# A softmax dispatch phase with its units as straight lists in a new order, and the inverse of the expert sums on ScalarE

## The edit

The phase's `PHI` and the later `YHI`, `YLO` share one array. The per-bank semaphore pairs become one counter each. The inverse of the expert sums is computed by ScalarE as exp(-ln(z)), with a new buffer `zl`, in place of VectorE's reciprocal. The expert maxima are taken per bank (16 experts, 512 columns each) by two VectorE instructions in place of one; the transpose waits for all three. The loops over units become loops over rounds of four units, in which each engine's operations stand as a list; `(i, r, k)` is unit 4i + r, bank k. The numbers of buffers and the arithmetic of everything else stay. In the diff below, four calls of a list stand on one line; helpers that only change their arguments are left out.

```diff
-        YHI = sb(root, "expert_out_high", [P, CH, P], F32R)
-        YLO = sb(root, "expert_out_low", [P, CH, P], F32R)
+        PY = sb(root, "phi_then_expert_out", [P, 2, SLOTS], F32R)
+        PHI = PY
+        YHI, YLO = (PY[:, k, :].rearrange("q (c h) -> q c h", c=CH) for k in range(2))
...
-        PHI = sb(front, "phi_transposed", [P, 2, SLOTS], F32R)
...
-            s_l = sems("p1_logits", 2)
-            s_mx = sem("p1_expert_max")
-            s_mx2 = sem("p1_slot_max")
+            s_l = sem("p1_logits")
+            s_mx = sem("p1_maxima")
             s_tr = sem("p1_max_transposed")
             s_mt = sem("p1_max_transposed_copied")
-            s_s1 = sems("p1_shift_experts", 2)
+            s_zl = sem("p1_expert_sum_log")
...
-                for a in range(UNITS + 3):
-                    u_ok, v_ok, w_ok = a < UNITS, 1 <= a <= UNITS, a >= 3
-                    if u_ok:
-                        logits(a, 0)
-                    if v_ok:
-                        turn_max(a - 1)
-                    if u_ok:
-                        logits(a, 1)
-                    if v_ok:
-                        shift_experts(a - 1)
-                    if w_ok:
-                        x_tilde(a - 3, 0)
-                    if v_ok:
-                        shift_slots(a - 1)
-                    if w_ok:
-                        x_tilde(a - 3, 1)
...
+                for i in range(-1, UNITS // TPB + 2):
+                    shift_slots(i - 1, 1, 1); x_tilde(i - 2, 3, 1); logits(i - 1, 3, 0); turn_max(i - 1, 2)
+                    logits(i - 1, 3, 1); shift_experts(i - 1, 2, 0); shift_experts(i - 1, 2, 1); x_tilde(i - 1, 0, 0)
+                    shift_slots(i - 1, 2, 0); x_tilde(i - 1, 0, 1); shift_slots(i - 1, 2, 1); turn_max(i - 1, 3)
+                    logits(i, 0, 0); shift_experts(i - 1, 3, 0); shift_experts(i - 1, 3, 1); logits(i, 0, 1)
+                    x_tilde(i - 1, 1, 0); shift_slots(i - 1, 3, 0); shift_slots(i - 1, 3, 1); x_tilde(i - 1, 1, 1)
+                    logits(i, 1, 0); turn_max(i, 0); logits(i, 1, 1); shift_experts(i, 0, 0)
+                    shift_experts(i, 0, 1); x_tilde(i - 1, 2, 0); shift_slots(i, 0, 0); x_tilde(i - 1, 2, 1)
+                    shift_slots(i, 0, 1); turn_max(i, 1); logits(i, 2, 0); shift_experts(i, 1, 0)
+                    shift_experts(i, 1, 1); logits(i, 2, 1); x_tilde(i - 1, 3, 0); shift_slots(i, 1, 0)
...
+                def sum_log(i, r):
+                    v = unit(i, r)
+                    if v is not None:
+                        e.wait_ge(s_zd, v + 1)
+                        e.activation(zl[v % 2][:, :], zd[v % 2][:, :], ACT.Ln).then_inc(s_zl)
+
+                def sum_inverse(i, r):
+                    v = unit(i, r)
+                    if v is not None:
+                        e.wait_ge(s_zl, v + 1)
+                        e.activation(rz[v % 2][:, :], zl[v % 2][:, :], ACT.Exp, scale=-1.0).then_inc(s_rz)
...
+                e.preload_act_table_set("natural_log_exp_and_others")
+                for i in range(-1, UNITS // TPB + 2):
+                    max_copied(i - 1, 1); exp_slots(i - 1, 0, 1); sum_log(i - 1, 0); sum_inverse(i - 1, 0)
+                    exp_experts(i - 1, 1, 0); exp_experts(i - 1, 1, 1); exp_slots(i - 1, 1, 0); exp_slots(i - 1, 1, 1)
+                    x_tilde_copied(i - 2, 3); max_copied(i - 1, 2); sum_log(i - 1, 1); exp_experts(i - 1, 2, 0)
+                    shift_kept(i - 1, 1); exp_experts(i - 1, 2, 1); sum_inverse(i - 1, 1); shift_kept(i - 1, 2)
+                    exp_slots(i - 1, 2, 0); max_copied(i - 1, 3); exp_slots(i - 1, 2, 1); sum_log(i - 1, 2)
+                    exp_experts(i - 1, 3, 0); sum_inverse(i - 1, 2); exp_experts(i - 1, 3, 1); exp_slots(i - 1, 3, 0)
+                    exp_slots(i - 1, 3, 1); max_copied(i, 0); shift_kept(i - 1, 3); shift_kept(i, 0)
+                    sum_log(i - 1, 3); exp_experts(i, 0, 0); sum_inverse(i - 1, 3); exp_experts(i, 0, 1)
+                    exp_slots(i, 0, 0)
...
+                def expert_max(i, r, k):
+                    v = unit(i, r)
+                    if v is not None:
+                        e.wait_ge(s_l, 2 * v + k + 1)
+                        e.tensor_reduce(mr[v % 2][:, k * HN // 2:(k + 1) * HN // 2], lg[v % 2][:, bank(k)].rearrange("q (n p) -> q n p", p=NP),
+                                        AX_X, ALU.max).then_inc(s_mx)
+
+                def slot_max(i, r):
+                    v = unit(i, r)
+                    if v is not None:
+                        e.wait_ge(s_l, 2 * (v + 1))
+                        if v >= 2:
+                            e.wait_ge(s_sm, v - 1)
+                        e.tensor_reduce(mr[v % 2][:, HN:G], lg[v % 2][:, :].rearrange("q (n p) -> q p n", p=NP), AX_X,
+                                        ALU.max).then_inc(s_mx)
...
-                for a in range(UNITS + 3):
-                    if a < UNITS:
-                        b = a % 2
-                        e.wait_ge(s_l[0], a + 1)
-                        e.wait_ge(s_l[1], a + 1)
-                        if a >= 2:
-                            e.wait_ge(s_tr, a - 1)
-                            e.wait_ge(s_sm, a - 1)
-                        e.tensor_reduce(mr[b][:, 0:HN], lg[b][:, :].rearrange("q (n p) -> q n p", p=NP), AX_X,
-                                        ALU.max).then_inc(s_mx)
-                        e.tensor_reduce(mr[b][:, HN:G], lg[b][:, :].rearrange("q (n p) -> q p n", p=NP), AX_X,
-                                        ALU.max).then_inc(s_mx2)
-                    if 1 <= a <= UNITS:
-                        v = a - 1
-                        e.wait_ge(s_ed[0], v + 1)
-                        e.wait_ge(s_ed[1], v + 1)
-                        e.tensor_reduce(zd[v % 2][:, :], ed[v % 2][:, :].rearrange("q (n p) -> q n p", p=NP), AX_X,
-                                        ALU.add).then_inc(s_zd)
-                        e.wait_ge(s_zd, v + 1)
+                for i in range(-1, UNITS // TPB + 2):
+                    slot_sums(i - 2); expert_max(i, 2, 0); expert_max(i, 2, 1); slot_max(i, 2)
+                    expert_sum(i, 1); expert_max(i, 3, 0); expert_max(i, 3, 1); slot_max(i, 3)
+                    expert_sum(i, 2); expert_max(i + 1, 0, 0); expert_max(i + 1, 0, 1); slot_max(i + 1, 0)
+                    expert_sum(i, 3); expert_max(i + 1, 1, 0); expert_max(i + 1, 1, 1); slot_max(i + 1, 1)
+                    expert_sum(i + 1, 0)
...
+                for i in range(-1, UNITS // TPB + 2):
+                    half_sum(i - 2, 2); dispatch(i - 2, 2, 0); dispatch(i - 2, 2, 1); half_sum(i - 2, 3)
+                    quarter_sum(i - 2, 2); dispatch(i - 2, 3, 0); quarter_sum(i - 2, 3); dispatch(i - 2, 3, 1)
+                    half_sum(i - 1, 0); dispatch(i - 1, 0, 0); dispatch(i - 1, 0, 1); half_sum(i - 1, 1)
+                    quarter_sum(i - 1, 0); quarter_sum(i - 1, 1); dispatch(i - 1, 1, 0); dispatch(i - 1, 1, 1)
```

More of the change, by code:

```diff
@@ L364, in build @@
             mt = [sb(ph, f"mt{b}", [P, TILE], F32R) for b in range(2)]
-            ed = [sb(ph, f"ed{b}", [P, HS]) for b in range(2)]
+            ed = [sb(ph, f"ed{b}", [P, HS]) for b in range(RD)]
             ec = [ECL[:, :, :, :].rearrange("q r t c -> q (r t c)")[:, b * HS:(b + 1) * HS] for b in range(RE)]
@@ L370, in build @@
             zd = [sb(ph, f"zd{b}", [P, HN]) for b in range(2)]
+            zl = [sb(ph, f"zl{b}", [P, HN]) for b in range(2)]
             rz = [sb(ph, f"rz{b}", [P, HN]) for b in range(2)]
@@ L405, in sync1 @@
-            def sync1(e):
[L406 to L415, removed]
@@ new lines, in unit, with rows, exps_stored @@
+            def unit(i, r):
+                return i * TPB + r if 0 <= i < UNITS // TPB else None
+            def sync1(e):
+                def rows(i, r):
+                    v = unit(i, r)
+                    if v is not None:
+                        if v == 0:
+                            for k in range(4):
+                                e.wait_ge(s_xnd[k], 16)
+                        if v >= RX:
+                            e.wait_ge(s_xa, 2 * (v - RX + 1))
+                        e.dma_start(xns[v % RX][:, :], XND[v % NT * TILE:(v % NT + 1) * TILE, :]).then_inc(s_xns[v % RX], 16)
+                def exps_stored(i, r):
+                    v = unit(i, r)
+                    if v is not None:
+                        e.wait_ge(s_ec, 2 * (v + 1))
+                        e.dma_start(EC[v // NT, v % NT], ec[v % RE]).then_inc(s_est[v % RE], 16)
+                for i in range(-1, UNITS // TPB + 2):
+                    rows(i - 2, 3)
+                    exps_stored(i - 2, 1)
+                    exps_stored(i - 2, 3)
+                    exps_stored(i - 1, 0)
+                    rows(i - 1, 1)
+                    exps_stored(i - 1, 2)
+                    rows(i - 1, 2)
+                    rows(i, 0)
@@ new lines, in tensor1, with logits, turn_max, shift_experts @@
+            def tensor1(e):
```

(132 more changed lines are left out.)

208 lines of the change are left out of this document (104 added, 104 removed).

## The computation

```python
x = L0_attn_inputs                     # (16, 512, 128)
xn = _layernorm(x, axis=-1)
s = _L0_attn_ref(xn, ...)
g = _silu(_L0_ffn_ref(xn, ...))
x = x + s * g
...                                    # second layer, likewise

# in _L0_ffn_ref: n = 64 experts, p = 32 slots
logits = (jnp.einsum('tzd,ed->tze', x, phi_w) + phi_b).reshape(t, z, n, p)
D = jax.nn.softmax(logits, axis=3)
C = jax.nn.softmax(logits, axis=2)
X_tilde = jnp.einsum('tznp,tzd->npd', D, x)
...                                    # clip, normalise, tanh
Y_tilde = jnp.einsum('npd,ndH->npH', X_tilde, expert_w) + expert_b[:, None, :]
Y = jnp.einsum('tznp,npH->tzH', C, Y_tilde)
```

## Baseline

| | |
|---|---|
| time, median of 3 runs (lowest to highest) | 1287.17 us (1284.61 to 1298.01) |
| the profiled execution's own time | 1291.49 us |
| its span | 1289.4 us |
| PE busy over the span | 1191.0 us, 92% |
| DVE busy | 1123.8 us, 87% |
| POOL busy | 1002.4 us, 78% |
| ACT busy | 848.2 us, 66% |
| mean granted TensorE clock | 0.972 |

### Its profile

One profiled execution on the slowest core, in us unless ns is written; L12 is line 12 of the kernel. 1 busy time (PEld: TensorE's weight loads), 2 busy tenths in 40 slices (PEclk: granted clock), 3 DMA queues, 4 the chain that ended last, 5 costly groups with the idle time before them and its releaser, 6 DMA issues. The chain is left out here.

```text
span 1289.4 us, 18203 instructions
## 1 busy us (share of the span) xinstructions
PE 1191.0 (92%) x4994; PEld 773.2 (60%) x4994; DVE 1123.8 (87%) x1596; ACT 848.2 (66%) x1680; POOL 1002.4 (78%) x804
## 2 busy tenths in 40 slices
PE   6599999999999999999769999999999999999973
PEld 2355555555565555555347776676776676776741
DVE  6899999999999999999547899899989998899853
ACT  2665565555656555655356887787877877777775
POOL 3498898888988888988558887777888787877720
PEclk9799999999999999999969999999999999999986
DMA  6433333333333333333554443444343434443400
GB/s 195 132 133 129 146 131 129 130 143 132 129 138 138 129 129 145 132 129 130 166 165 141 137 147 111 144 132 130 123 147 99 146 116 140 133 145 107 131 17 17
DMA packets 123221, 167.39 MB, mean 130 GB/s; under 512 B 7153, under 2 KB 99313, under 8 KB 122993
## 3 DMA queue, kind: packets, MB, share of 16 engines
q1 hardware_dynamic: 122688, 164.65, 37.2%
q10 hardware_dynamic: 434, 1.59, 0.4%
HBM read 90.71 MB, written 75.50 MB: 129 GB/s over the span
## 5 line engine op out<-in xcount | busy, mean ns | idle before, releaser
L137 POOL TENSOR_TENSOR exp_slots_loaded<-exp_slots_loaded,slot_max 128x1024 f32<-128x1024 f32 x128 | 332.7, 2619 | 56.7 <-DMA exp_slots_loaded<-exp_slots 56.2
L554 POOL TENSOR_TENSOR dd<-ed,rz 128x512 f32<-128x512 f32 x256 | 263.2, 1050 | 58.2 <-DVE rz L543 58.2
L455 PE MATMUL acc<-dd,xns 128*128 128x512 f32 x512 | 261.0, 592 | 1.3 <-POOL dd L554 1.3
L1205 DVE TENSOR_TENSOR clo<-ct,chi 128x512 fp32r<-128x512 f32 x256 | 172.7, 679 | 55.7 <-ACT chi L1046 54.9
L490 ACT ACTIVATE ed<-lg 128x512 f32<-128x512 f32 x256 | 139.0, 595 | 84.0 <-PE lg L440 84.0
L530 DVE TENSOR_REDUCE mr<-lg 128x32 fp32r<-128x1024 f32 x128 | 154.5, 1207 | 24.8 <-PE lg L426 24.6
L562 POOL TENSOR_TENSOR ch<-exp_slots_loaded 128x512 f32<-128x512 f32 x128 | 164.8, 1288 | 0.0
L1046 ACT ACTIVATE chi<-ct 128x512 fp32r<-128x512 f32 x256 | 150.4, 594 | 19.5 <-PE ct L794 18.3
L794 PEld LDWEIGHTS ct<-identity,exp_slots_loaded 128*128 128x128 f32 x1024 | 125.8, 142 | 60.3 <-issue 20.3
L794 PE MATMUL ct<-identity,exp_slots_loaded 128*128 128x128 f32 x1024 | 153.8, 275 | 7.8 <-DVE clo L1205 4.8
L424 PE MATMUL lg<-phi_transposed,xn_transposed 128*128 128x512 f32 x256 | 157.2, 614 | 2.2 <-PEq L352 1.8
(11 more groups left out here) (191 smaller groups left out, 2435.2 us busy)
## 6 DMA issues: line engine op xcount, KB each, us to landing
exp_slots<-exp_slots_loaded SPq DMA_DIRECT2D x128, 512.0 KB, 2.7
exp_slots_loaded<-exp_slots SPq DMA_DIRECT2D x128, 512.0 KB, 3.9
xns<-xn_rows SPq DMA_DIRECT2D x128, 64.0 KB, 1.8
expert_w<-in_expert_w SPq DMA_DIRECT2D x8, 512.0 KB, 5.2
b_xraw<-in_xT SPq DMA_DIRECT2D x16, 256.0 KB, 3.8
out_t<-b_ti SPq DMA_DIRECT2D x16, 256.0 KB, 2.2
xn_rows<-slot_max SPq DMA_DIRECT2D x2, 1024.0 KB, 5.1
xn_rows<-slot_sum SPq DMA_DIRECT2D x2, 1024.0 KB, 5.3
```

Of the source, the lines that this page charges most:

```text
L137: e.tensor_tensor(rows, rows, joined(SM, b)[:, h].unsqueeze(2).broadcast_to([P, TPB, GC * EPC, NP]), ALU.mult).then_inc(s_we)
L455: e.matmul(acc[k][:, :], xns[w % RX][:, :], dd[w % RX][:, bank(k)], start=tile == 0, stop=tile == NT - 1, skip_group_check=True).then_inc( ...
L554: e.tensor_tensor(dd[v % RX][:, bank(k)].rearrange("q (n p) -> q n p", p=NP), ed[c][:, bank(k)].rearrange("q (n p) -> q n p", p=NP), rz[c] ...
L1205: e.tensor_tensor(clo[c % RC][:, :], ct[c % 2][:, :], hi_f32(chi[c % RC][:, :]), ALU.subtract).then_inc(c_l)
```

## Forecast, written ahead of the run

The prediction took VectorE and TensorE together to bound the dispatch phase, TensorE setting the floor. From 1287 us, 4.41 to 4.28 us a unit over 128 units gave 17 us: 1270 us, range 1255 to 1293.

## On the chip

Run time went down by 3.0%.

The changed kernel takes 1252.99 us (median; 1248.45 to 1256.21) against 1292.59 us for the kernel before (1284.61 to 1298.09), four runs of each: a ratio of 0.9696, 95% interval 0.9623 to 0.9769. The span of the profiled execution fell from 1289.4 to 1252.3 us. The last copy of `acc`, the end of the dispatch phase, starts at 629.7 us in the trace before and at 597.2 us in the one after: 32.5 of the 37.1 us lie in the phase. The other 4.6 us lie behind it, in code that did not change.

The account below looks back on a forecast made before the run.

Parts of the forecast that it names:

- what bounds the phase: Dispatch phase, 300 to 560 us: VectorE busy 248.24 and TensorE 253.60 of 260 us; after the change TensorE sets the minimum.
- the relief of VectorE: VectorE in the dispatch phase: work per unit falls by 0 to 0.35 us, from 4.21 to about 4.03.
- the step from the floor to the forecast: Dispatch phase: from TensorE's 4.21 us a unit to an expected 4.28, a gain of 17 us, 1270 us.
- the floor: TensorE, dispatch phase: ten matmuls, two products, one transpose take 4.21 us a unit; at most 26 us gain, 1261 us.
- the imperfect order: Dispatch phase: three engines chained through two PSUM buffers cannot interleave perfectly, so 4.28 us a unit, not 4.21.
- the start: Dispatch phase before the change: 118 units in 520 us, 4.41 us a unit, some 564 us for 128 units.
- The way to the other side: ScalarE's logarithm ahead of expert exponentials: chain grows 0.3 us a unit, half shows, 1306 us; slower by over 1% 0.12.

## Afterwards

### Why the kernel became faster, and by more than was forecast

**The main cause.** In the dispatch phase of the kernel before, TensorE had 16.6 us of work in a round of four units, but a round took 17.74 us. Two waits of TensorE made up the difference. In every unit its second shift behind a dispatch product waited about 0.13 us for ScalarE's second expert exponential. Once a round its transpose waited 0.58 us for the maxima of VectorE, which with 16.7 us of work of its own was late behind the slot sum. Taking the reciprocal off VectorE and starting its maxima on the first PSUM bank removed the second wait: with both in the old loop a round took 17.13 us. The new order removed most of the first: 16.69 us, TensorE's own work within 0.15 us. 32 rounds x 1.05 us = 33.6 us; the phase ended 32.5 us earlier. No part does it alone. With the rest of the change in place, taking back the inverse cost 0.68 us a round (the phase ended 22.1 us later), taking back the split of the maxima 0.41 (13.0 us), and using the old loop with both parts in it 0.44 (14.1 us). The new order without the two parts gave 0.04 us a round: there VectorE's work and a wait of 0.8 to 0.9 us for both banks of logits filled the round.

**Right: what bounds the phase.** The forecast named TensorE and VectorE together, and said that the new kernel's floor is TensorE's matmuls. Summed from start to start, TensorE's work is 16.56 of the 16.69 us of a round. Its busy time, 259.9 of 260 us, proves nothing by itself: with the inverse put between the two expert exponentials of the old loop it was busy 260.00 of 260 us as well, at 17.69 us a round.

**Right: the relief of VectorE.** It was forecast that VectorE's work falls from 4.21 to about 4.03 us a unit. It is 250.22 us in 260, and 260 / 4.17 are 62.4 units: 4.01 us. The split costs little: a unit with the split and the reciprocal takes VectorE 3.78 us, one with the reciprocal alone 3.71. The Trainium skill, page "Perfetto Trace Analysis", section "Optimizing Scalar/DVE Operations", gives about 125 ns of data-access overhead for a VectorE instruction on PSUM; the 0.07 us measured here are less, and decide.

**Missed: the size, in the step from the floor to the forecast.** The forecast took 4.21 us as TensorE's floor, held that no order is perfect, and put 4.28 us a unit, 17 us of gain and 1270 us. It also held that the phase can give 26 us at most, 1261 us. Measured are 4.17 us a unit, 33.6 us of gain in the phase and 1253 us, just under the lower bound of 1255. Three terms were off. The first is the floor: the step from matmul to matmul was read as 0.24 us from two rounded starts; over three steps it is 0.233, and ten matmuls, two products of 0.86 and a transpose of 0.09 are 4.14 us, not 4.21, which is 9 us over 128 units. The second is the 0.07 us that was added for the imperfect order, without a row to size it: the new order leaves 0.03, another 5 us. The third is the start: 118 units in 520 us were counted as 4.41 us each, where a round of 17.74 us makes 4.435, 3 us. With the 17 forecast they make the 34. By the medians the kernel gained 39.6 us; most of the rest is the kernel before, which measured 1292.59 us where the forecast started from 1287.17. The Trainium skill, page "TensorE: Matmul & The Clock Gate", section "Wait — 56ns, not 53.3ns?", gives 215.7 ns from start to start for 512 columns on a warm array (2.4 GHz). This trace has 233 ns for its fp32r matmuls at a granted clock of 1.00, the same level, so the figure would have put the floor too low.

**What the forecast did not look at is where the order acts.** It argued from means over all units. The timeline of the kernel before showed units of 4.28 us in three of four and of 4.86 us in the one with the slot sum. In the old loop relieving VectorE only brings the fourth down to the others: with both parts in it all four took 4.28 us, and the kernel 1270.62 us, the very figures forecast for the whole change. That agreement is luck: the forecast's 4.28 is 4.21 and 0.07, while the measured 4.28 is 4.14 and one wait of TensorE. Its second shift behind the dispatch product stood idle about 0.13 us for the second expert exponential, so that a product and two shifts took 1.45 us. The new order puts a bank of the next unit's logits ahead of the product, or a product between the two shifts; where it does the former, the same three matmuls take 1.32 us, and the mean unit falls to 4.17. That is the order's 14 us. The forecast counted the order as a loss only and named no wait that it would remove.

**The way to the other side was real, but covered.** It was feared that the logarithm, ahead of an expert exponential in ScalarE's order, would lengthen the chain of maximum, transpose, shift, exponential and logits by 0.3 us a unit, half of it visible, and bring 1306 us. In the changed kernel ScalarE waits 13.0 us for the sums in 120 units, 0.11 us a unit, and hardly any of it can show, as TensorE's own work fills all but 0.13 us of a round. In the old loop the same move did cost, but through the inverse and not through the logarithm's wait: with the inverse put between the two expert exponentials three units of four grew from 4.28 to 4.40 us, and that took back almost all that the fourth unit had won (17.69 us a round against 17.74). In these three ScalarE still waited 0.54 us for TensorE behind the logarithm. Moved behind the expert exponentials, the three went back to 4.28.

**What stays open.** The trace after is another 4.6 us shorter behind the phase (655.1 us against 659.7). In the seven other traces of kernels with that same code, the one before among them, this stretch took 649.7 to 660.6 us, so nothing is to be read from it. The merged counters and the shared memory were not tried apart from the order; all three together, without the other two parts, gave 0.04 us a round. The new order also changes the lists of ScalarE, GpSimd and the transfers, and no run separates them from TensorE's: that TensorE's list removes the wait is read from its timeline. With the inverse late on ScalarE but one maximum a unit, the fourth unit of the old loop stayed at 4.57 us: there the transpose still waits 0.3 us for the maxima behind the slot sum, and splitting the maxima removed it. After the change GpSimd is busy 247.03 of 260 us, close to full as well; no run tests whether it would be the next limit.

### What to carry to other kernels

Where two engines are both above 95% busy, take the work of each over a whole period (here four units, since one instruction comes once in four), from starts and not from durations, and compare it with the period: the difference is what order and split can give, and a part that only relieves one engine stops at the other's next wait. TensorE's busy share cannot tell this: it was 260.00 of 260 us at 17.69 us a round and 259.90 at 16.69. Look for the wait that repeats in every unit: 0.13 us in each of 128 units is about 17 us, and removing most of it gave 14. And when work moves to an engine with room, where it stands in that engine's order decides: a ScalarE instruction of 0.22 us ahead of an exponential that TensorE waits for cost 0.12 us in each of three units, almost as much as the move gave in the fourth; between two slot exponentials it cost those three nothing.

### What the runs showed of the hardware

Splitting a VectorE maximum over 1024 PSUM columns into two over 512 cost 0.07 us in starts (3.78 against 3.71 us a unit), though the records sum to more: 2 x 687 ns against about 1,210 ns. Likewise the 353 ns reciprocal occupied VectorE for about 0.27 us from its start to the next (314.85 to 315.12); with all that it moves around it, a unit without it takes VectorE 0.33 us less (3.45 against 3.78, both with the maxima split). With TensorE and GpSimd both closer to full than before, GpSimd's product into `dd` takes 1050 ns before and after, and VectorE's expert sum 1209 and 1210 ns. Two 512-column exponentials of ScalarE with a 32-column one between them start 0.61 us apart (305.92, 306.53), though the records last 0.60 and 0.22 us. The slot sum's record is longer where no reciprocal stands ahead of it: 1.93 us before (315.12), 2.06 us after (311.01), 1.86 and 1.98 from its start to the next.
